# The fifth rank of the mixes in time quarters, and a new order of the calls on every engine

**Profiler page.** The page is one execution under the profiler, slowest core; times in us unless marked ns, Lnnn a source line. Parts: engine busy times, 40 slices in busy tenths (PEclk is TensorE's granted clock), DMA queues, the critical chain, the costliest instruction groups (busy, mean ns, idle before and its releaser), DMA issues. The chain is left out here.

```text
span 788.7 us, 15956 instructions
## 1 busy us (share of the span) xinstructions
PE 736.4 (93%) x6362; PEld 492.7 (62%) x6362; DVE 598.1 (76%) x1118; ACT 385.2 (49%) x763; POOL 299.1 (38%) x297
## 2 busy tenths in 40 slices
PE   7899999996999989999999999999998899998867
PEld 5578657872687457845785568746775567455443
DVE  2674697768967998799877898788778989797441
ACT  1223225653268435653577228833584368328512
POOL 3231463108620583148322751076314931650000
PEclk9999999998999999999999999999999999999979
DMA  9662223202000100001000100010000100000100
GB/s 295 231 228 74 81 81 108 108 13 69 2 28 1 43 13 29 2 1 54 28 2 2 37 18 29 1 54 2 1 2 1 54 2 2 26 28 2 54 1 27
DMA packets 17737, 36.15 MB, mean 46 GB/s; under 512 B 2560, under 2 KB 4096, under 8 KB 17664
## 3 DMA queue, kind: packets, MB, share of 16 engines
q1 hardware_dynamic: 14624, 33.30, 12.3%
q10 hardware_dynamic: 3040, 1.84, 0.8%
HBM read 26.75 MB, written 8.39 MB: 45 GB/s over the span
## 5 line engine op out<-in xcount | busy, mean ns | idle before, releaser
L2543 POOL TENSOR_TENSOR xmix<-xmix,xa 128x512 f32<-128x512 f32 x80 | 97.8, 1244 | 181.1 <-DVE xmix L1796 181.0
L2565 POOL TENSOR_TENSOR prod<-R,KV 128x512 f32<-128x512 f32 x96 | 107.5, 1150 | 37.2 <-PE CHPA L608 20.5
L1364 ACT ACTIVATE st<-av,half 32x512 f32<-32x512 f32 x64 | 74.6, 1165 | 9.1 <-DVE av L1923 7.7
L1881 DVE TENSOR_TENSOR av<-CHPA,KV 128x512 f32<-128x512 f32 (+1 forms) x128 | 73.1, 613 | 4.5 <-PE CHPA L608 4.2
L1796 DVE SCALAR_TENSOR_TENSOR xmix<-CHPA,chan,sx 128x256 f32<-128x256 f32 x128 | 53.0, 476 | 20.0 <-PE PB L511 10.2
L530 PE MATMUL PC<-sqb,sq_fWk 128*128 128x256 f32 x256 | 64.0, 404 | 4.3 <-DVE sqb L1989 4.3
L678 PE MATMUL PC<-sq_Wo,y 128*128 128x512 f32 x128 | 60.9, 616 | 6.2 <-DVE y L1959 6.2
L530 PE MATMUL PB<-xmix,sq_Wk 128*128 128x256 f32 x256 | 60.0, 384 | 1.0 <-ACT W L1263 1.0
L1898 DVE TENSOR_REDUCE yred<-av 128x64 f32<-128x512 f32 (+1 forms) x96 | 60.9, 675 | 0.1
L537 PE MATMUL PC<-sq_fWv,kk 128*128 128x512 f32 x128 | 59.4, 602 | 1.4 <-ACT xc L1410 1.4
L530 PEld LDWEIGHTS PC<-sqb,sq_fWk 128*128 128x128 f32 x256 | 50.1, 201 | 15.6 <-DVE sqb L1989 5.9
(11 more groups left out here) (163 smaller groups left out, 1341.3 us busy)
## 6 DMA issues: line engine op xcount, KB each, us to landing
x<-x_rows SPq DMA_DIRECT2D x15, 512.0 KB, 3.3
x<-in_x SPq DMA_DIRECT2D x8, 512.0 KB, 3.8
x_rows<-x SPq DMA_DIRECT2D x8, 512.0 KB, 2.9
out_x<-x SPq DMA_DIRECT2D x8, 512.0 KB, 3.1
y<-in_ctx SPq DMA_DIRECT2D x7, 512.0 KB, 6.1
sq_Wv<-in_square SPq DMA_DIRECT2D x1, 1024.0 KB, 13.4
sq_Wk<-in_square SPq DMA_DIRECT2D x1, 1024.0 KB, 16.3
sq_Wo<-in_square SPq DMA_DIRECT2D x1, 1024.0 KB, 6.0
```

What stands on the lines that cost most here:

```text
L1364: act.activation(st[dst:dst + 32, :, q // 2, :, lo:lo + S], blocks, ACT.Copy, scale=half[src, 0:1]).then_inc(st_ready, 1)
L1881: dve.tensor_tensor(by_pair(dst, h), by_pair(CHPA[:, ct * CHUNK:ct * CHUNK + nb * h * h], h), value, ALU.mult).then_inc(av_ready, 1)
L2543: pool.tensor_tensor(m, m, xa[:, ct:ct + 2, 1:L + 1], ALU.add).then_inc(mix_ready, 1)
L2565: pool.tensor_tensor(by_pair(prod[:, ct, :], h), r, k, ALU.mult).then_inc(prod_pool, 1)
```

**Starting point.**

| | before |
|---|---|
| time, median of 3 runs | 789.03 us (788.64 to 789.10) |
| the profiled execution | 790.49 us, span 788.7 us |
| TensorE busy | 736.4 us (93%), weight loads 492.7 us |
| VectorE busy | 598.1 us (76%) |
| ScalarE busy | 385.2 us (49%) |
| GpSimd busy | 299.1 us (38%) |
| HBM over the span | 26.75 MB read, 8.39 MB written, 45 GB/s |
| mean granted clock of TensorE | 0.986 |

**Computes.**

```python
# layer 0, for each sample: C = 256, CI = 128, N = 512
theta, phi, g = conv1x1(x), conv1x1(ctx), conv1x1(ctx)
y = ((theta.T @ phi) / N) @ g.T
x = batchnorm(conv1x1(y)) + x
# layer 1: B = 8, L = 256, C = 512, 32 heads of 16
xa = ln(x); sx = shifted(xa) - xa
xxx = xa + sx * maa_x
t = tanh(xxx @ maa_w1).reshape(B, L, 5, 32)       # five ranks of 32
m = einsum('blfd,fdc->blfc', t, maa_w2)           # five mixes: w, k, v, r, g
xw, xk, xv, xr, xg = (xa + sx * (maa[j] + m[:, :, j]) for j in range(5))
w = exp(-exp(time_decay + tanh(xw @ decay_w1) @ decay_w2))
r, k, v, gate = xr @ Wr.T, xk @ Wk.T, xv @ Wv.T, silu(xg @ Wg.T)
# step by step in time: out = r . (faaaa * k v + s);  s = k v + w * s
x = x + (groupnorm(out) * gate) @ Wo.T
xc = ln(x); xk2, xr2 = xc + sxc * fmaa_k, xc + sxc * fmaa_r
x = x + sigmoid(xr2 @ fWr.T) * (square(relu(xk2 @ fWk.T)) @ fWv.T)
```

**Patch.** The fifth rank is computed in four time quarters of 64 steps, one on each of four column groups, in place of two halves of 128. ScalarE reads it in eight calls of 64 steps in place of four of 128, so that `tmix_ready` counts 11 for each sample in place of 7. Beside that the programs of all five engines have another order, and in the DMA queue the square weights come in another order.

```diff
@@ TensorE, a_ranks @@
                 for kt in range(CT):
-                    for th in range(TT):
-                        mm = pe.matmul(PB[DM * th:DM * (th + 1), 768:768 + P], maa_w1[:, kt, P:P + DM],
-                                       zbuf[:, kt * L + th * P:kt * L + (th + 1) * P],
+                    for n in range(4):
+                        mm = pe.matmul(PB[DM * n:DM * (n + 1), 768:768 + L // 4], maa_w1[:, kt, P:P + DM],
+                                       zbuf[:, kt * L + n * L // 4:kt * L + (n + 1) * L // 4],
                                        start=(kt == 0), stop=(kt == CT - 1))
@@ TensorE, a_first_mixes and a_decay2 @@
-                pe.wait_ge(tmix_ready, 7 * (a + 1))
+                pe.wait_ge(tmix_ready, 11 * (a + 1))
@@ ScalarE, a_ranks @@
                 for g in [2, 3]:
-                    for th in range(TT):
-                        act.activation(tmix_g[DM * g:DM * (g + 1), th * P:(th + 1) * P], PB[DM * th:DM * (th + 1), 768:768 + P],
-                                       ACT.Tanh).then_inc(tmix_ready, 1)
+                    for n in range(4):
+                        act.activation(tmix_g[DM * g:DM * (g + 1), n * L // 4:(n + 1) * L // 4],
+                                       PB[DM * n:DM * (n + 1), 768:768 + L // 4], ACT.Tanh).then_inc(tmix_ready, 1)
@@ DMA queue, the start of its program @@
+                load_weight("fWr")
+                load_weight("Wr")
                 load_weight("Wv")
-                load_weight("Wk")
                 keep_x1(0)
-                load_weight("Wo")
+                load_weight("fWk")
                 load_ahead_ctx(2)
                 keep_x1(1)
+                load_weight("Wk")
+                load_weight("Wo")
                 load_ahead_x(2)
                 load_x(1)
-                load_weight("fWr")
                 load_ahead_ctx(3)
                 keep_x1(2)
                 load_ahead_x(3)
                 load_weight("Wg")
-                load_weight("Wr")
-                load_weight("fWk")
@@ TensorE, the start of its program @@
                 a_phi_g(0, 0)
                 a_phi_g(0, 1)
+                a_att(0)
                 setup(0)
-                a_phi_g(1, 0)
-                a_att(0)
                 a_theta(0)
                 a_wa(0)
+                a_x1(0)
+                a_phi_g(1, 0)
                 a_phi_g(1, 1)
-                a_x1(0)
+                a_turn(0, (x1_ready, 2))
+                a_theta(1)
                 a_att(1)
+                a_ranks(0)
                 a_wa(1)
-                a_theta(1)
-                a_turn(0, (x1_ready, 2))
                 a_x1(1)
-                a_ranks(0)
+                a_first_mixes(0, (xa_ready, 5))
@@ TensorE, sample 7 @@
                 c_turn_y(6, 0)
+                b_visit(7, 2)
+                a_gate(7, 0)
                 c_turn_y(6, 1)
-                b_visit(7, 2)
                 c_wo(6, 0, 0)
                 c_wo(6, 0, 1)
                 b_visit(7, 3)
-                a_gate(7, 0)
                 c_wo(6, 1, 0)
                 c_wo(6, 1, 1)
                 a_gate(7, 1)
+                a_gate(7, 2)
                 b_visit(7, 4)
-                a_gate(7, 2)
                 c_turn(6, 0)
+                a_gate(7, 3)
                 c_turn(6, 1)
-                a_gate(7, 3)
```

More of the change, by code:

```diff
@@ L746, in program @@
                 a_key(0, 1)
+                a_key(0, 2)
+                a_key(0, 3)
+                a_theta(2)
+                a_mix(0, 4, (mix_scaled, 8))
+                a_wa(2)
+                a_value(0, 0)
+                a_x1(2)
+                a_value(0, 1)
                 a_phi_g(3, 0)
+                a_receptance(0, 0)
+                a_receptance(0, 1)
+                a_value(0, 2)
                 a_phi_g(3, 1)
[L749 to L753, removed]
-                a_theta(3)
[L755 to L761, removed]
+                a_value(0, 3)
+                a_att(3)
+                a_receptance(0, 2)
+                a_turn(1, (mix_scaled, 10))
+                a_receptance(0, 3)
+                a_theta(3)
                 a_wa(3)
-                a_receptance(0, 3)
                 a_gate(0, 0)
+                a_x1(3)
                 a_gate(0, 1)
-                a_x1(3)
                 a_gate(0, 2)
+                a_phi_g(4, 0)
                 b_visit(0, 0, (xa_ready, 10))
-                a_phi_g(4, 0)
                 a_phi_g(4, 1)
@@ L782, in program @@
                 a_decay(1)
+                b_visit(0, 2, (mix_scaled, 12))
+                a_decay2(1)
                 a_att(5)
-                a_decay2(1)
                 a_theta(5)
+                a_key(1, 0)
                 a_mix(1, 2, (av_ready, 10))
-                a_key(1, 0)
+                a_key(1, 1)
                 a_wa(5)
                 b_visit(0, 3, (mix_scaled, 16))
+                a_key(1, 2)
+                a_key(1, 3)
                 a_x1(5)
-                a_key(1, 1)
-                a_key(1, 2)
                 b_visit(0, 4)
                 a_phi_g(6, 0)
-                a_key(1, 3)
+                a_phi_g(6, 1)
                 b_turn_k(0)
-                a_phi_g(6, 1)
+                a_mix(1, 3, (av_ready, 18))
                 b_turn_v(0)
-                a_mix(1, 3, (av_ready, 18))
+                a_value(1, 0)
+                a_value(1, 1)
                 a_theta(6)
+                b_sums(0, 0)
                 a_att(6)
[L802 to L806, removed]
+                a_value(1, 2)
                 b_sums(0, 1)
-                a_value(1, 1)
-                a_value(1, 2)
                 a_value(1, 3)
                 a_receptance(1, 0)
+                a_mix(1, 4, (mix_scaled, 18))
+                a_wa(6)
+                a_receptance(1, 1)
+                a_receptance(1, 2)
+                a_x1(6)
+                a_receptance(1, 3)
+                a_turn(2, (mix_scaled, 20))
                 a_phi_g(7, 0)
-                a_receptance(1, 1)
                 a_phi_g(7, 1)
-                a_receptance(1, 2)
-                a_receptance(1, 3)
                 b_reads(0, 0)
                 b_reads(0, 1)
-                a_att(7)
-                a_turn(2, (mix_scaled, 20))
                 a_gate(1, 0)
@@ L938, in program @@
                 b_visit(3, 1)
-                c_receptance(1, 1, 1)
+                c_turn_y(2, 0)
+                c_value(1, 1, 0)
+                c_value(1, 1, 1)
                 a_decay(4)
-                c_value(1, 1, 0)
-                c_turn_y(2, 0)
-                c_value(1, 1, 1)
+                c_wo(2, 0, 0)
+                c_turn_y(2, 1)
+                b_visit(3, 2)
                 a_decay2(4)
-                b_visit(3, 2)
-                c_turn_y(2, 1)
-                c_wo(2, 0, 0)
                 c_wo(2, 0, 1)
@@ L1085, in program @@
                 c_receptance(4, 0, 1)
+                c_receptance(4, 1, 0)
+                c_receptance(4, 1, 1)
                 a_receptance(6, 0)
@@ L1118, in program @@
                 a_key(7, 3)
+                b_visit(6, 3)
+                c_turn_y(5, 1)
+                c_wo(5, 0, 0)
+                c_wo(5, 0, 1)
                 b_visit(6, 4)
                 c_wo(5, 1, 0)
-                c_turn(5, 0)
                 c_wo(5, 1, 1)
@@ L1465, in program @@
                 b_vrow(0)
+                b_first(0)
+                b_sums(0, 0)
+                b_block_decay(0)
+                a_att(6)
                 a_theta(6)
-                a_att(6)
-                b_sums(0, 0)
-                b_keep_r(0)
                 b_sums(0, 1)
                 a_value(1)
+                b_keep_r(0)
                 b_expand(0, 0, 0)
@@ L1555, in program @@
                 c_sig(1)
+                c_affine(2, 0)
                 a_decay(4)
-                c_affine(2, 0)
+                c_affine(2, 1)
                 a_decay2(4)
-                c_affine(2, 1)
+                a_key(4)
+                b_block_decay(3)
                 c_xc(2, 0)
-                a_key(4)
+                c_xc(2, 1)
                 b_krow(3)
                 b_first(3)
-                c_xc(2, 1)
                 b_vrow(3)
+                b_sums(3, 0)
                 a_value(4)
-                b_block_decay(3)
-                b_sums(3, 0)
+                b_sums(3, 1)
                 b_keep_r(3)
-                c_relu(2)
-                b_sums(3, 1)
+                a_xa(5)
+                a_receptance(4)
                 b_expand(3, 0, 0)
-                a_receptance(4)
                 b_expand(3, 1, 0)
@@ L1647, in program @@
                 a_xa(7)
+                b_square(5, 0)
+                a_receptance(6)
+                b_square(5, 1)
                 c_sig(4)
-                b_square(5, 0)
-                b_square(5, 1)
                 b_std(5, 0)
@@ L2067, in program @@
                 a_z(1)
-                b_wprod(0)
+                a_wa(2)
+                a_x1(2)
```

(92 more changed lines are left out.)

470 lines of the change are left out of this document (221 added, 249 removed).

**Effect.** New time over old: 0.9873, so faster.

The changed kernel takes 779.12 us (777.28 to 780.34, 4 runs) where the kernel before took 789.06 us (788.64 to 789.10, 4 runs). The ratio is 0.9873, with a 95% interval of 0.9853 to 0.9893: 1.3% faster, and 6.7 us less than the 785.8 us that were predicted. The profiled execution took 779.2 us, with a span of 777.4 us, TensorE busy 728.9 us (736.4 before), ScalarE 390.7 us (385.2 before) and a mean granted clock of 0.996 (0.986 before).

What follows compares the result with a forecast made beforehand. The prediction took TensorE, busy 736.44 of 789 us, to bound the kernel. 789.0 less 4.2 for the shorter rank plus 1 for the tanh calls, with the order at about nothing, gave 785.8 us, range 781 to 791.5.

Steps and rivals of the forecast that it cites:

- The worth of the order: Whole span: reordered calls only move TensorE's 52.6 idle us; between 3 us gained and 4 lost, likeliest about nothing.
- The shorter rank: Fifth rank on TensorE: 0.55 us in place of 1.07, saving 0.52 us for each of eight samples, 4.2 us.
- The tanh calls: ScalarE, between ranks and first mixes: four more calls, mixes perhaps 0.6 us later; cost 0 to 2 us in all, likeliest 1.
- The loads: Start, DMA queue: sample 0 is freed earlier, but behind three square weights now loaded first; no size of its own.

**Why the prediction was wrong.**

The direction was right and the size was not: the forecast was 3.3 us faster, with 781 to 791.5 us as its range, and the kernel became 9.9 us faster. The main cause of the measured time is the new order of the calls, which the prediction took to be worth about nothing. With the fifth rank left in halves and only the order changed, the kernel took 778.07 us, ratio 0.9861; on another chip it took 779.71 us beside 780.00 us for the full change. That the forecast came out as a gain at all was partly luck: its gain was put on the shorter rank, which alone made the kernel slower.

**The worth of the order, the step that failed.** The prediction said that an order can only move TensorE's 52.6 idle us, that these lie mostly in the start and the last 190 us, and that no stretch shows where many of them go; it let the order be worth between 3 us gained and 4 lost. The order was worth about 10 us. The profile before did have the place: of the 52.6 us, 12.0 lay between 100 and 300 us, and the longest single wait of TensorE's list there was 3.6 us at the output projection of sample 0, for the y that VectorE gates, in a stretch of 28.6 us at a clock of 0.88. The full diff moves `c_affine` and `c_gate`, which make that y, ahead of other work just there. With the new order in this stretch alone the wait was gone and the kernel 3.1 us faster (786.70 us, ratio 0.9961). With the new order from 503 us on alone it was 2.5 us faster (787.83 us, 0.9968), and with the new order up to 169 us alone it gained nothing (789.44 us, 0.9995).

**An order can take busy time away too.** The prediction left out the clock. From the kernel before to halves in the new order, with the same matmuls, TensorE's busy time fell in the traces from 736.4 to 730.6 us and its idle time from 52.3 to 45.7 us, and the mean clock rose from 0.986 to 0.993. By the scatter of the runs the clock goes with 1.4 to 2.5 us of the 11, an estimate.

**The shorter rank, taken one for one.** The prediction argued that TensorE, 98% busy in the middle, bounds the kernel, and that 4.2 us less of its work is nearly 4.2 us less time. The rank's instructions took 8.5 - 5.2 = 3.3 us less. But the quarters in the old order made the kernel slower, 793.47 us, ratio 1.0047, and in the new order halves and quarters came out equal. The traces of the new order split this: in six of seven intervals from one fifth rank to the next the quarters saved 0.3 to 0.5 us, as the step says, and in the one between samples 3 and 4 they lost 1.8 to 3.2 us to two waits for VectorE and, in two of three traces, a fall of the clock. The step holds where nothing else ends last, and a busy share doesn't tell where that is.

**The tanh calls, taken to cost about 1 us.** Their durations were nearly right (about 0.6 us more predicted for a sample, 0.75 measured), but the cost was set against ScalarE's idle half in place of TensorE's list, which runs strictly in order behind them. With eight tanh calls in place of four and nothing else the kernel took 791.67 us, ratio 1.0021, 2.0 us more, though these eight calls took only 1.34 us. That is within the 0 to 2 us of the prediction and twice its likeliest value. The other half of the quarters' loss of 4 us in the old order is not explained: when the first mixes no longer waited for the tanh calls (4.3 us of waiting became 0.2), the kernel stayed at 793.19 us, ratio 1.0044.

**The loads.** The prediction saw a risk in the three square weights that the new order loads first. It is the other way round: with the engines in the new order and the loads in the old one the kernel took 792.52 us, ratio 1.0023, since TensorE wanted Wr at about 60 us and stood still 10.1 us for it. The new loads with the new order up to 169 us gained nothing, but the new order needs them.

**What stays open.** With halves, the tested parts of the order (none, 3.1 and 2.5 us) sum to 5.6 of about 10 to 11 us. The traces put 1.7 us at the end, where the half clock is shorter, and 1.2 us between 200 and 503 us; neither was run alone, and the parts may also help each other. With quarters, the new order up to 194 us was worth 7.1 us and from there on 7.5 us, which together are the whole. How the gain divides between shorter waits and clock is only estimated: fillers in the two waits of sample 2 kept the clock up but brought nothing (790.79 us with 14, 789.57 us with 6), while twelve at the end of the new order brought 1 to 2 us (777.64 against 779.71 us).

**What to carry to other kernels.**

A share of busy time near 100% on an engine that runs a fixed list does not make each saving on it count: the same 0.42 us came through in six intervals of this kernel and was lost in a seventh. Before a saving is counted, follow what comes behind it, add the step on another engine that gets longer, and where two changes come together run each alone. When a diff reorders calls, take the longest single waits of the most loaded engine one by one, and look whether the producer of each was moved forward; and check the loads against the new time of first use, since the old order of the loads cost 12.8 us here, most of it at one late weight. Narrower tiles on one engine can mean more calls for the engine that reads them, each with nearly the cost of the wide one.

**What the runs showed of the hardware.**

- A tanh call on 32 partitions took 266 ns for 128 columns and 215 ns for 64: half the columns saved a fifth of the time. Eight calls of 64 columns took 1.88 us when each read another group of 32 partitions than its neighbour (they began 0.24 us apart), and 1.34 us when two neighbours in a row read the same one (the second began 0.12 us behind the first).
- The fifth rank on four column groups took 0.65 us for 32 instructions of 64 columns, against 1.07 us for 16 instructions of 128 columns on two.
- One kernel's time scattered by 5.4 us (786.6 to 792.0) in one job, with the clock's mean at 0.983 to 0.993; a difference of single runs below 0.5% says little in such a kernel.
- The same sixteen matmuls near the start took 3.69 us in some traces and 5.2 to 6.1 us in others, with the same calls of TensorE ahead of them.
- Twelve float32 filler matmuls of 128x256, 5.7 us in all, put into waits of 1.1, 2.4 and 3.4 us kept the clock at 1.00 where it had fallen to half for 6.8 us, and the kernel took 1 to 2 us less. Twenty-six of them, 11.7 us in all, kept it up as well, and the kernel took 2 to 3 us more.
